# Routing product on POOL behind the up product, f16 halves of queries and keys, key layout by DMA

**Trace summary.** The page is one execution under the profiler, slowest core; times in us unless marked ns, Lnnn a source line. Parts: engine busy times, 40 slices in busy tenths (PEclk is TensorE's granted clock), DMA queues, the critical chain, the costliest instruction groups (busy, mean ns, idle before and its releaser), DMA issues.

```text
span 785.7 us, 12216 instructions
## 1 busy us (share of the span) xinstructions
PE 612.8 (78%) x4120; PEld 329.5 (42%) x4120; DVE 609.2 (78%) x1136; ACT 388.4 (49%) x715; POOL 370.6 (47%) x365
## 2 busy tenths in 40 slices
PE   0047878799968788998878888898999996667873
PEld 0023323254434344554434444554455543345642
DVE  5966799876699899777798998877857778566764
ACT  3144533344355564664247465574275563626772
POOL 4102344332366774663266675472364754524441
PEclk9999978999999999999989999999999999655555
DMA  4035623210631302002522311103233221122000
GB/s 138 0 100 155 188 83 120 92 56 9 189 97 57 103 29 80 29 22 69 168 74 68 102 48 62 35 3 115 81 102 102 89 76 35 40 77 88 29 15 14
DMA packets 45663, 59.75 MB, mean 76 GB/s; under 512 B 6368, under 2 KB 29408, under 8 KB 45600
## 3 DMA queue, kind: packets, MB, share of 16 engines
q1 hardware_dynamic: 45600, 58.96, 25.0%
HBM read 52.38 MB, written 6.55 MB: 75 GB/s over the span
## 4 chain that ended last, share of the span: by engine, by line
DVE 34%; PE 25%; issue 16%; POOL 12%; ACT 8%; DMA 4%; SPq 1%; POOLq 0%; DVEq 0%; ACTq 0%
POOL pr_lo L560 7%; PE gate_ps L1023 6%; PE up_ps L1023 6%; DVE th L786 4%; DVE mx L835 4%; DVE hb L792 3%; DVE th L778 3%; PE y_ps L1034 2%; DVE now L936 2%; PE y_ps L1036 2%; PE y_ps L1035 2%; DVE top L909 2%; DVE stats L765 2%; POOL h_lo L537 2%; PE score_ps L1083 2%
## 5 line engine op out<-in xcount | busy, mean ns | idle before, releaser
L537 POOL TENSOR_TENSOR h_lo<-hb,h_hi 128x512 f16<-128x512 f32 x100 | 121.2, 1212 | 226.2 <-ACT h_hi L620 226.2
L560 POOL TENSOR_TENSOR pr_lo<-pr,pr_hi 128x512 f16<-128x512 f32 x112 | 137.6, 1239 | 28.3 <-ACT pr_hi L672 28.3
L620 ACT ACTIVATE h_hi<-hb 128x512 f16<-128x512 f32 x100 | 62.5, 625 | 146.1 <-DVE hb L792 129.0
L778 DVE SCALAR_TENSOR_TENSOR th<-th,gate_ps 128x512 f32<-128x512 f32 x100 | 68.2, 682 | 45.0 <-ACT th L615 44.2
L1023 PE MATMUL up_ps<-xT_hi,w_hi 128*128 128x512 f16 x200 | 77.8, 389 | 22.9 <-DVE hb L792 20.3
L667 ACT ACTIVATE pr<-score_ps 128x512 f32<-128x512 f32 x128 | 75.4, 589 | 40.0 <-PE score_ps L1098 26.4
L1023 PE MATMUL gate_ps<-xT_hi,w_hi 128*128 128x512 f16 x200 | 78.5, 393 | 19.0 <-DVE th L778 19.0
L1034 PE MATMUL y_ps<-h_hi,w_hi 128*128 128x512 f16 x200 | 78.8, 394 | 6.5 <-DVE res L807 6.5
L672 ACT ACTIVATE pr_hi<-pr 128x512 f16<-128x512 f32 x128 | 80.7, 630 | 4.0
L835 DVE TENSOR_REDUCE mx<-score_ps 128x2 f32<-128x512 f32 x96 | 65.6, 687 | 19.5 <-PE score_ps L1083 19.0
L1036 PE MATMUL y_ps<-h_lo,w_hi 128*128 128x512 f16 x200 | 78.1, 391 | 0.0
(11 more groups left out here) (177 smaller groups left out, 1303.9 us busy)
## 6 DMA issues: line engine op xcount, KB each, us to landing
arena<-experts SPq DMA_DIRECT2D x25, 384.0 KB, 4.0
cb<-c_scratch SPq DMA_DIRECT2D x32, 256.0 KB, 3.5
arena<-ctx_heads SPq DMA_DIRECT2D x16, 384.0 KB, 4.2
qz<-q_scratch SPq DMA_DIRECT2D x84, 64.0 KB, 2.3
cb<-c_scratch SPq DMA_DIRECT2D x16, 224.0 KB, 3.2
cb<-c_scratch SPq DMA_DIRECT2D x16, 192.0 KB, 2.9
cb<-c_scratch SPq DMA_DIRECT2D x16, 160.0 KB, 2.9
res<-x SPq DMA_DIRECT2D x4, 512.0 KB, 5.1
```

The costliest lines, as they stand in the source:

```text
L537: nc.gpsimd.tensor_tensor(h_lo[t % (LAG + 1)][:, :], hb[t % 2][:, :], h_hi[t % (LAG + 1)][:, :], ALU.subtract).then_inc(h_lo_ready, 1)
L560: nc.gpsimd.tensor_tensor(pr_lo[(8 * m + e) % 3][:, :], pr[e % 2][:, :], pr_hi[e % 4][:, :], ALU.subtract).then_inc(pr_lo_ready, 1)
L778: nc.vector.scalar_tensor_tensor(th[:, :], th[:, :], 1.0, gate_ps[:, :], ALU.add, ALU.mult).then_inc(gate_used, 1)
```

**Timings so far.**

| | before |
|---|---|
| time, median of 3 runs (lowest, highest) | 787.79 us (785.79, 787.84) |
| the profiled execution: its time, its span | 787.57 us, 785.7 us |
| TensorE matmul busy | 612.8 us (78%) |
| VectorE busy | 609.2 us (78%) |
| ScalarE busy | 388.4 us (49%) |
| GpSimd (POOL) busy | 370.6 us (47%) |
| chain that ended last, by engine | DVE 34%, PE 25%, issue 16%, POOL 12%, ACT 8%, DMA 4% |

**Reference program.**

```python
x = x + wkv(w, u, layernorm(x), ctx)                       # recurrence over 128 positions
x = x + moe(layernorm(x), gate_w, w13, w2, sw13, sw2)      # below
x = x + attention(layernorm(x), ctx, ctx)                  # 8 heads of 16 rows, softmax(q.k / 16).v
x = x + ball(layernorm(x) @ weight * scale)

# moe, H = 256, I = 176, 16 experts, 6 of them chosen for each token
scores = softmax(x @ gate_w.T)
combine = normalized top-6 of scores, else 0
for each expert e:  out += combine[:, e] * (silu(x @ g_e) * (x @ u_e)) @ w2_e
out += silu(x @ sg) * (x @ su) @ sw2                       # shared expert
```

**Change tried.** The routing factor is no longer multiplied into the gate product by VectorE. VectorE makes `hb = th * up`, and POOL multiplies `hb` by the factors in place. The f16 high half of `hb` on ScalarE and the low half on POOL come later in the order of slots: from slot 2 of the tile to slots 0 and 1 of the next one. Queries and keys become two f16 halves. Keys are loaded once for each sample (128x256), split by ScalarE and POOL, stored to a scratch in HBM, and laid into the stacked tile by six transfers, as queries were already; before, a stacked copy of the keys came from the host, and ScalarE and VectorE split it in place. There are 4 query and key buffers for all samples instead of 2 (4 for the last two samples). The shift row of the scores is scaled by 1/512, against a constant row of 512. In the wkv stage POOL makes the difference of `now`, and VectorE the sum and the clamp in one instruction.

```diff
@@ POOL, experts
-                if r == 2 and 0 <= t < TILES * BLOCKS:
+                if r == 2 and 0 <= t < TILES * BLOCKS and t % TILES >= OPEN:
+                    c = ROUTED * (t // TILES) + t % TILES - OPEN
+                    pool.wait_ge(h_ready, t + 1)
+                    pool.wait_ge(route_in[c % 3], parts_in[c])
+                    nc.gpsimd.tensor_tensor(hb[t % 2][:, :], hb[t % 2][:, :], cb[c % 3], ALU.mult).then_inc(h_routed, 1)
+                t -= 1
+                if r == 1 and 0 <= t < TILES * BLOCKS:
                     pool.wait_ge(h_hi_ready, t + 1)
                     nc.gpsimd.tensor_tensor(h_lo[t % (LAG + 1)][:, :], hb[t % 2][:, :], h_hi[t % (LAG + 1)][:, :],
                                             ALU.subtract).then_inc(h_lo_ready, 1)
@@ POOL, attention and wkv
+                if a == K_LOW:
+                    pool.wait_ge(k_hi_ready, m + 1)
+                    nc.gpsimd.tensor_tensor(k_parts[m % 2][:, 1, :], kn[m % 2], k_parts[m % 2][:, 0, :],
+                                            ALU.subtract).then_inc(k_lo_ready, 1)
+                        nc.gpsimd.tensor_tensor(now, kT[h][:, :, :], top[:, :, 0:POS], ALU.subtract).then_inc(own_diff, 1)
@@ ACT, experts
-                    if r == 2:
-                        act.wait_ge(h_ready, t + 1)
+                t -= 1
+                if 0 <= t < TILES * BLOCKS:
+                    if r == 0:
+                        if t % TILES >= OPEN:
+                            act.wait_ge(h_routed, ROUTED * (t // TILES) + t % TILES - OPEN + 1)
+                        else:
+                            act.wait_ge(h_ready, t + 1)
                         if t > LAG:
                             act.wait_ge(y_done, t - LAG)
                         nc.scalar.activation(h_hi[t % (LAG + 1)][:, :], hb[t % 2][:, :], ACT.Copy).then_inc(h_hi_ready, 1)
@@ ACT, attention
+                if a == K_HIGH:
+                    nc.scalar.activation(k_parts[m % 2][:, 0, :], kn[m % 2], ACT.Copy).then_inc(k_hi_ready, 1)
-                if a == 2:
-                    nc.scalar.activation(ks[i][0:STACK, :, :], kraw, ACT.Copy).then_inc(ks_hi_ready, 1)
@@ DVE, experts
-                        if j >= OPEN:
-                            c = ROUTED * (t // TILES) + j - OPEN
-                            dve.wait_ge(route_in[c % 3], parts_in[c])
-                            nc.vector.tensor_tensor(th[:, :], th[:, :], cb[c % 3], ALU.mult).then_inc(route_used, 1)
-                            dve.wait_ge(route_used, c + 1)
@@ DVE, attention and wkv
-                if a == 3:
-                    dve.wait_ge(ks_hi_ready, m + 1)
-                    low = ks[qk_buffer(m)][64:STACK, :, :]
-                    nc.vector.tensor_tensor(low, kraw[64:STACK, :, :], low.bitcast(F32), ALU.subtract).then_inc(ks_ready, 1)
-                        link(nc.vector.scalar_tensor_tensor(now, kT[h][:, :, :], wu[:, h, 1:2], top[:, :, 0:POS],
-                                                            ALU.add, ALU.subtract))
-                        nc.vector.tensor_scalar(now, now, CLAMP, None, ALU.min).then_inc(own_ready, 1)
+                    if u == 2:
+                        dve.wait_ge(own_diff, c + 1)
+                        nc.vector.tensor_scalar(now, now, wu[:, h, 1:2], CLAMP, ALU.add, ALU.min).then_inc(own_ready, 1)
@@ tiles
-        q_hi = sb("q_hi", [P, FEAT], F32R)
-        qz = [sb(f"qz{i}", [P, PAIRS, 2 * FEAT], F32R) for i in range(2)] + late_qz
-        ks = [sb(f"ks{i}", [P, PAIRS, FEAT], F32R) for i in range(2)] + late_ks
+        q_parts = sb("q_parts", [P, 2, FEAT], F16)
+        qz = [sb(f"qz{i}", [P, PAIRS, 2 * FEAT], F16) for i in range(QK)]
+        ks = [sb(f"ks{i}", [P, PAIRS, FEAT], F16) for i in range(QK)]
@@ SP, attention: keys, 14 to 7 slots ahead of the sample's start
+                if a == K_LOAD:
+                    sp.dma_start(kn[m % 2], ctx_pos[m]).then_inc(kn_in[m % 2], 16)
+                if a == K_OUT:
+                    sp.dma_start(k_scratch[i].rearrange("s c t -> c s t"), k_parts[m % 2][:, :, :]).then_inc(k_out[m % 2], 16)
+                if a == K_IN:
+                    for row, part, head in ((0, 0, 0), (16, 0, 0), (32, 0, 4), (48, 0, 4), (64, 1, 0), (80, 1, 4)):
+                        src = k_scratch[i, part, head * CH:(head + PAIRS) * CH, :].rearrange("(p c) t -> c p t", c=CH)
+                        sp.dma_start(ks[i][row:row + CH, :, :], src).then_inc(ks_in[i], 16)
-                    sp.dma_start(kraw, ctx_heads[m]).then_inc(kraw_in, 16)
```

More of the change, by code:

```diff
@@ L6 @@
 F32 = mybir.dt.float32
-F32R = mybir.dt.float32r
 F16 = mybir.dt.float16
@@ L29 @@
 STACK = 6 * CH
+QK = 4
 LN_EPS = 1e-5
@@ L56 @@
 PLAN_END = 6
+K_LOAD, K_HIGH, K_LOW, K_OUT, K_IN = -14, -12, -11, -10, -7
+SHIFT_UNIT = 512.0
 LOAD_LEAD, SPLIT_LEAD = 6, 6
@@ L80, in attn_start @@
     return SLOTS * (m // BB + 1) + ATTN_OFFSET + gap * (m % BB)
[L83 to L96, removed]
 def attn_steps(slot):
-    return [(m, slot - attn_start(m)) for m in range(BATCH) if 0 <= slot - attn_start(m) <= attn_plan(m)["ffn"] + PLAN_END]
+    return [(m, slot - attn_start(m)) for m in range(BATCH) if K_LOAD <= slot - attn_start(m) <= attn_plan(m)["ffn"] + PLAN_END]
 def wkv_steps(slot):
@@ L181, in score_banks, with build @@
     return bank_of, before
-def build(nc, x, ctx_feat, ctx_heads, experts, gate_w, decay_bonus, ffn_w, ffn_scale, eye, out):
+def build(nc, x, ctx_feat, ctx_pos, experts, gate_w, decay_bonus, ffn_w, ffn_scale, eye, out):
     misc_no, score_no = bank_uses()
@@ L188, in build @@
     c_scratch = nc.dram_tensor("c_scratch", (2, EXPERTS, TOK), F32, kind="Internal").ap()
-    q_scratch = nc.dram_tensor("q_scratch", (4, 2, P, FEAT), F32, kind="Internal").ap()
-    m_scratch = nc.dram_tensor("m_scratch", (4, HEADS, FEAT), F32, kind="Internal").ap()
+    q_scratch = nc.dram_tensor("q_scratch", (QK, 2, P, FEAT), F16, kind="Internal").ap()
+    k_scratch = nc.dram_tensor("k_scratch", (QK, 2, P, FEAT), F16, kind="Internal").ap()
+    m_scratch = nc.dram_tensor("m_scratch", (QK, HEADS, FEAT), F16, kind="Internal").ap()
     with ExitStack() as ctx:
@@ L197, in bank @@
             return ctx.enter_context(nc.psum_tensor(name, [P, 512], F32))
-        with ExitStack() as over:
-            late_qz = [over.enter_context(nc.sbuf_tensor(f"late_qz{i}", [P, PAIRS, 2 * FEAT], F32R)) for i in range(2)]
-            late_ks = [over.enter_context(nc.sbuf_tensor(f"late_ks{i}", [P, PAIRS, FEAT], F32R)) for i in range(2)]
         w_hi = sb("w_hi", [P, 3, TILES, FEAT], F16)
@@ L212, in build @@
         ysb = arena[:, 0:HALF * TOK].rearrange("p (h t) -> p h t", h=HALF)
-        kraw = arena[0:STACK, 4 * FEAT:8 * FEAT].rearrange("p (a k) -> p a k", a=PAIRS)
+        kn = [arena[:, (4 + i) * FEAT:(5 + i) * FEAT] for i in range(2)]
         vb = [arena[:, (8 + i) * FEAT:(9 + i) * FEAT].rearrange("p (h t) -> p h t", h=HALF) for i in range(2)]
@@ L279, in build @@
         q = sb("q", [P, FEAT])
-        q_hi = sb("q_hi", [P, FEAT], F32R)
-        q_lo = q[:, :].bitcast(F32R)
-        qz = [sb(f"qz{i}", [P, PAIRS, 2 * FEAT], F32R) for i in range(2)] + late_qz
-        ks = [sb(f"ks{i}", [P, PAIRS, FEAT], F32R) for i in range(2)] + late_ks
+        q_parts = sb("q_parts", [P, 2, FEAT], F16)
+        k_parts = [arena[:, (6 + i) * FEAT:(7 + i) * FEAT].bitcast(F16).rearrange("p (s t) -> p s t", s=2) for i in range(2)]
+        qz = [sb(f"qz{i}", [P, PAIRS, 2 * FEAT], F16) for i in range(QK)]
+        ks = [sb(f"ks{i}", [P, PAIRS, FEAT], F16) for i in range(QK)]
         v_hi = [sb(f"v_hi{i}", [P, HALF, HEADS, CH + 1], F16) for i in range(2)]
@@ L286, in build @@
         mx = [sb(f"mx{i}", [P, HALF, HEADS]) for i in range(2)]
-        shift = sb("shift", [HEADS, FEAT], F32R)
+        shift = sb("shift", [HEADS, FEAT], F16)
         pr = [sb(f"pr{i}", [P, 2 * FEAT]) for i in range(2)]
@@ L329, in build @@
         top_ready = sem("top_ready")
+        own_diff = sem("own_diff")
         own_ready = sem("own_ready")
@@ L344, in build @@
         gate_used = sem("gate_used")
-        route_used = sem("route_used")
         route_set = sem("route_set")
@@ L357, in build @@
         h_ready = sem("h_ready")
+        h_routed = sem("h_routed")
         h_hi_ready = sem("h_hi_ready")
@@ L369, in build @@
         q_lo_ready = sem("q_lo_ready")
-        kraw_in = sem("kraw_in")
-        ks_hi_ready = sem("ks_hi_ready")
-        ks_ready = sem("ks_ready")
+        kn_in = [sem(f"kn_in{i}") for i in range(2)]
+        k_hi_ready = sem("k_hi_ready")
+        k_lo_ready = sem("k_lo_ready")
+        k_out = [sem(f"k_out{i}") for i in range(2)]
+        ks_in = [sem(f"ks_in{i}") for i in range(QK)]
         vb_in = [sem(f"vb_in{i}") for i in range(2)]
         v_ready = sem("v_ready")
-        q_out = [sem(f"q_out{i}") for i in range(4)]
-        qz_in = [sem(f"qz_in{i}") for i in range(4)]
-        spare_set = sem("spare_set")
+        q_out = [sem(f"q_out{i}") for i in range(QK)]
```

(87 more changed lines are left out.)

**Predicted.** TensorE and VectorE were taken to share the limit from the start to the last attention stage. Of 39 us of TensorE's waits about 32 would go: 787.8 less 32 gives 756 us, range 732 to 782.

**After the run.** The edit cost 1.4% of the run time.

The changed kernel takes 797.05 us (median of 4 runs, 796.49 to 797.60) against 786.79 us before on the same chip (4 runs, 783.60 to 787.84). The ratio is 1.0137, with a 95% interval of 1.0104 to 1.0171: slower by about 10 us. The profiled execution took 796.49 us, its span 794.6 us.

What follows compares the result with a forecast made beforehand.

Steps and rivals of the forecast that it cites:

- POOL takes the product, and most of it is hidden: POOL's list: 88 products of about 1212 ns, 107 us, mostly hidden in 226.2 us idle ahead of its subtraction.
- The down projection's delay of two tiles as slack: Expert tiles: the down projection runs two tiles late, so most of POOL's 107 us of products is hidden.
- A relief of VectorE wins about 32 us: Up and gate matmuls: taking about 91 us off VectorE removes about 32 us of TensorE's waits.
- TensorE's 39 us of waits for VectorE: Before the next up and gate matmuls: TensorE waited 20.3 us for the up product and 19.0 for the gate product.
- The f16 scores and the key layout count as nothing: Attention scores and key layout by DMA: no effect counted, because the transfers are asked for early.
- The way to the other side: Dense stretches: POOL's in-order queue becomes the pace and holds ScalarE; time near 800 us, chance of slower 0.13.
- The prediction's own sum: Dense stretch: POOL's busy time goes from 65.08 to about 86 of 100 us, so some gain is lost.

Runs made afterwards that it cites:

- the routing part alone: The kernel before with only the routing product on POOL behind the up product, later hb halves and factor buffers released by POOL: 803.03 us, ratio 1.0209.

**Why the prediction was wrong.**

The main cause of the measured outcome is the engine that makes the routing product. With the product at its new place but made by VectorE the kernel took 773.07 us; made by POOL it took 797.05 us. These 24 us turn a gain of 14 us into a loss of 10.

Point by point:

- **POOL takes the product, and most of it is hidden, because POOL idled 226 us ahead of its subtraction and the down projection is two tiles late: this is the step that failed.** The product's length was near the forecast (1327 ns for 1212), but idle time summed over the span was taken for room at the place where the product goes. Cutting the product to 64 of 512 columns took 84.6 us off POOL and 44.9 us off the time: more than half of it was exposed. A product of the same size on POOL that nobody waited for, beside the product on VectorE, brought the time from 773.07 to 793.69 us. In the blocks where POOL also has the wkv products this cost 5 to 8 us for each block, and 1.2 us in the block without them (read from the blocks of one execution each; no run took the wkv work away). There the tile's product waits at the head of POOL's list or stands behind other work, and what stands behind it comes late.
- **The down projection's delay of two tiles as slack: it shields TensorE, but not ScalarE.** TensorE waited only 2.8 us for POOL's low half. But ScalarE's high half stands in one list with the tanh of the tiles and the exponentials of the attention, and it waited 82.4 us for POOL's product. (Before, it waited 146.1 us for VectorE, at an earlier place in its list; what counts is what stands behind the wait.) In the last block, without wkv work, the changed kernel lost 6.7 us to the product on VectorE, and the idle product only 1.2. With both halves of `hb` one slot later, and POOL as loaded as before, the whole kernel took 777.62 us. So it is more a matter of place in the lists than of load. Moving every second low half of the probabilities from POOL to VectorE took 45.5 us off POOL and gave 801.30 us, no gain; but VectorE got 35.2 us busier in that run, so it shows less.
- **A relief of VectorE wins about 32 us, out of TensorE's 39 us of waits for VectorE: the size came out in one run, by another path.** With the product on POOL cut to 64 of 512 columns the kernel took 752.13 us, 34 us under the kernel before. But TensorE's waits for VectorE's two products were still 29.4 us there, so about 10 of the 39 went and not 32. In its place TensorE's own busy time was 24.1 us shorter (588.7 after 612.8), with the f16 score matmuls (112.9 us in sum after 148.3). That the sizes agree is luck.
- **The f16 scores and the key layout count as nothing: both have an effect.** The f16 scores shortened TensorE's score matmuls from 585 to 435 ns in the largest group. Without the routing part, the rest of the change took 777.90 us, 8 us under the kernel before; the key remainder that left VectorE is in this too, so the share of the f16 scores is not separated. Against it stands a cost that was not seen: the block inputs arrive later. VectorE's norm waited 11.9 us for `x`, where it waited 2.4 us before. SyncE's in-order queue issues 2.71 us of key layout ahead of it, and it holds factor loads for POOL; with the routing part alone, without the new key layout, the wait was 7.0 us. With the inputs asked for nine slots earlier the wait was gone, and the changed kernel took 787.04 us.
- **The way to the other side was named rightly and priced rightly (near 800 us), and its chance of 0.13 was too small.** It said that POOL's list becomes the pace of the dense stretches and holds ScalarE. From 425 to 470 us of the changed kernel POOL was busy 40.11 of 45 us, and ScalarE's wait for it is the 82.4 us above. The prediction's own sum pointed there: about 86 of 100 us on POOL in a dense stretch (80.91 measured), in a list that also has to wait for other engines.

What is not separated: how much of the idle product's 20.6 us is waiting in POOL's list, and how much is that VectorE's own instructions got longer beside a busier POOL. VectorE's busy time rose from 577.5 to 592.2 us with the same instructions. In the first block it rose by 6.3 us, as much as the time did (5.3 us); in the next two it rose by 6.1 us, and the time by 13.9.

**What to carry to other kernels.**

An engine at 47% has no room as such: look at the stretch and at the list in which the new instruction will stand, what waits behind it, and what the instruction itself will wait for. When work moves to a slower engine, ask who consumes it next: if that engine works through a list in order, give the consumer a later place (here one slot was worth 19.4 us), or leave the work where it is. Read a change of several parts by stages, since here a gain of 14 us and a loss of 24 us by the engine hid in a difference of 10 us. And where a forecast's size comes out, look whether the waits that it named are the ones that went.

**What the runs showed of the hardware.**

The same multiplication of 128x512 fp32 took 1327 ns on POOL and 817 to 844 ns on VectorE. The Trainium skill's GPSIMD Engine Reference (Performance versus the Vector engine) puts a two-input elementwise operation at about twice VectorE's time; here it was about 1.6 times (1327 over 817 or 844).

Some of VectorE's instructions took longer beside a product on POOL. Between the two kernels that differ by the idle product on POOL, VectorE's scans over 128 elements went from a mean of 695 to 839 ns and its weight low halves from 1113 to 1154 ns, while `th`, which reads PSUM, stayed at 682 ns. The Trainium skill's SBUF — State Buffer (SBUF: two separate sides) says that a GpSimd instruction and a VectorE instruction with two SBUF inputs lock one pair of ports for their whole length, and the later one blocks. The traces agree in that `th`, with one input in PSUM, did not change. POOL's total load does not set the length: with the product back on VectorE in its old place, and POOL busy 388.7 us (370.6 before), the scans took 756 ns where they took 602 before, and VectorE's own product with two SBUF inputs took 844 ns without the idle product and 833 ns with it. No run here isolates the lock.
